# Rope in an adaLN block: the addition of its two halves moves from GpSimd to VectorE

**Profile.** How to read it: one execution, slowest core, us unless ns; L and a number is a source line. 1 busy time by engine, 2 the same in 40 slices (tenths; PEclk the granted TensorE clock), 3 DMA queues, 4 the chain that set the end, 5 groups by cost and what they waited for, 6 DMA issues and landing times.

```text
span 966.3 us, 14280 instructions
## 1 busy us (share of the span) xinstructions
PE 820.8 (85%) x3712; PEld 644.7 (67%) x3712; DVE 605.5 (63%) x1484; ACT 521.4 (54%) x1274; POOL 527.1 (55%) x425
## 2 busy tenths in 40 slices
PE   6888788887978888888988799888888797878887
PEld 3666676775757766666767677667676575657666
DVE  4757566664856474665747484746666475757676
ACT  3355655555565565655555655565555556656431
POOL 2454937374645745384636555482737464564664
PEclk9998999899999999899989999999999999989999
DMA  9735435362545346452537244543546254536501
GB/s 343 222 101 151 115 99 138 107 177 65 144 138 139 78 109 174 115 146 69 137 119 192 48 121 143 147 109 91 135 122 174 65 132 121 148 80 159 136 12 54
DMA packets 125591, 122.58 MB, mean 127 GB/s; under 512 B 10240, under 2 KB 92800, under 8 KB 123520
## 3 DMA queue, kind: packets, MB, share of 16 engines
q1 hardware_dynamic: 125568, 122.31, 46.8%
HBM read 78.23 MB, written 44.04 MB: 127 GB/s over the span
## 4 chain that ended last, share of the span: by engine, by line
PE 26%; POOL 25%; issue 20%; DVE 17%; ACT 10%; DMA 1%; DVEq 1%; POOLq 0%; SPq 0%; ACTq 0%
POOL ptlo L1001 10%; PE bank L443 9%; PE bank L445 7%; PE bank L444 7%; POOL ropeA L990 7%; POOL qklo L995 5%; ACT prob L766 3%; ACT prob L775 3%; DVE bank L1162 2%; POOL wqkvlo L982 2%; DVE ropeB L1146 2%; DVE ropeB L1148 2%; ACT ctxhi L897 2%; DVE prob L1176 1%; DVE ropeA L1144 1%
## 5 line engine op out<-in xcount | busy, mean ns | idle before, releaser
L1001 POOL TENSOR_TENSOR ptlo<-ptraw,pthi 128x512 fp32r<-128x512 f32 x160 | 202.3, 1293 | 105.5 <-ACT pthi L780 105.5
L990 POOL TENSOR_TENSOR ropeA<-ropeA,ropeB 128x512 f32<-128x512 f32 x80 | 103.2, 1290 | 177.3 <-DVE ropeB L1148 177.1
L443 PE MATMUL bank<-hThi,wqkvhi 128*128 128x512 f32 (+1 forms) x448 | 177.8, 397 | 1.4 <-DVE hTlo L1304 1.0
L445 PE MATMUL bank<-hThi,wqkvlo 128*128 128x512 f32 (+1 forms) x448 | 174.1, 389 | 0.0
L444 PE MATMUL bank<-hTlo,wqkvhi 128*128 128x512 f32 (+1 forms) x448 | 174.1, 389 | 0.0
L443 PE MATMUL bank<-wohi,ctxhi 128*128 128x512 f32 x256 | 113.2, 442 | 59.0 <-DVE ctxlo L1354 59.0
L751 ACT ACTIVATE qkhi<-ropeA 128x512 fp32r<-128x512 f32 x80 | 50.5, 631 | 199.9 <-POOL ropeA L990 199.9
L766 ACT ACTIVATE prob<-bank,negmax 128x128 f32<-128x128 f32 (+3 forms) x256 | 131.3, 523 | 47.4 <-DVE negmax L1162 47.1
L995 POOL TENSOR_TENSOR qklo<-ropeA,qkhi 128x512 fp32r<-128x512 f32 x80 | 103.3, 1292 | 62.7 <-ACT qkhi L751 62.7
L1354 DVE TENSOR_TENSOR ctxlo<-bank,ctxhi 128x256 fp32r<-128x256 f32 x128 | 48.4, 420 | 131.4 <-ACT ctxhi L897 131.4
L1162 DVE CUSTOM_DVE_ANT_0 bank<-bank,const 128x128 f32<-128x128 f32 (+3 forms) x256 | 116.9, 510 | 13.1 <-PE bank L445 12.6
(11 more groups left out here) (148 smaller groups left out, 1506.8 us busy)
## 6 DMA issues: line engine op xcount, KB each, us to landing
turned<-prob SPq DMA_DIRECT2D x256, 128.0 KB, 2.5
ptraw<-turned SPq DMA_DIRECT2D x64, 512.0 KB, 3.8
rawq<-in_Wq SPq DMA_DIRECT2D x8, 1024.0 KB, 5.6
rawo<-in_Wo SPq DMA_DIRECT2D x8, 1024.0 KB, 7.4
turned<-prob SPq DMA_DIRECT2D x128, 64.0 KB, 1.8
ptraw<-turned SPq DMA_DIRECT2D x32, 256.0 KB, 3.0
rawo<-in_wmod SPq DMA_DIRECT2D x2, 1024.0 KB, 9.8
ptraw<-in_wmod SPq DMA_DIRECT2D x2, 1024.0 KB, 9.7
```

What stands on the lines that cost most here:

```text
L443: nc.tensor.matmul(out, whi, xhi, start=start, stop=False)
L445: return nc.tensor.matmul(out, wlo, xhi, start=False, stop=stop)
L990: nc.gpsimd.tensor_tensor(ropeA[:, q, :], ropeA[:, q, :], ropeB[:, q, :], ALU.add).then_inc(s_rot, 1)
L1001: nc.gpsimd.tensor_tensor(ptlo[:, j, :], ptraw[i % 2][:, j, :], pthi[:, j, :].bitcast(F32), ALU.subtract).then_inc(s_ptlo, 1)
```

**Timings so far.**

| | before |
|---|---|
| median of 3 runs | 970.34 us (969.73 to 976.41) |
| profiled execution, its own time | 968.45 us |
| profiled span | 966.3 us |
| busy PE / PEld | 820.8 (85%) / 644.7 us (67%) |
| busy DVE | 605.5 us (63%) |
| busy POOL | 527.1 us (55%) |
| busy ACT | 521.4 us (54%) |
| chain that ended last | PE 26%, POOL 25%, issue 20%, DVE 17%, ACT 10% |
| of it by line | `ptlo` 10%, `ropeA` L990 7%, `qklo` 5%, all POOL |

**Task.**

```python
def _rope(x, pos):                      # D = 128, half = 64
    ...
    x1, x2 = (x[..., :half], x[..., half:])
    return jnp.concatenate([x1 * cos - x2 * sin, x1 * sin + x2 * cos], axis=-1)
...
q = h @ Wq + bq;  k = h @ Wk + bk;  v = h @ Wv + bv      # B=2, S=512, HID=512
q = _rope(q, pos);  k = _rope(k, pos)
scores = jnp.einsum('bgrsd,bgtd->bgrst', qg, k) / jnp.sqrt(jnp.float32(D))
probs = jax.nn.softmax(jnp.where(causal, scores, finfo.min), axis=-1)
ctx = jnp.einsum('bgrst,bgtd->bgrsd', probs, v)
x = x + ga * (ctx @ Wo + bo)
```

**Patch.** GpSimd's `rotate` goes. VectorE makes the same addition, in the same place in memory, directly behind the three operations of each rope; it waits for the last of them first. ScalarE's wait for it (`s_rot`) stays as it was, and GpSimd keeps `qk_low` in the same order among its other work.

```diff
@@ GpSimd
-                def rotate(g, b, k):
-
-                    r = rope_no(k)
-                    q = parity(b, r)
-                    pool.wait_ge(s_rope, unit(g, b) * ROPES + (r + 1))
-                    nc.gpsimd.tensor_tensor(ropeA[:, q, :], ropeA[:, q, :], ropeB[:, q, :], ALU.add).then_inc(s_rot, 1)
...
                 wlow(0, QS[2])
-                rotate(0, 0, K_)
                 wlow(0, QS[3])
                 qk_low(0, 0, K_)
                 for k in QS:
-                    rotate(0, 0, k)
                     qk_low(0, 0, k)
                 for k in (K_, QS[0]):
-                    rotate(0, 1, k)
                     qk_low(0, 1, k)
...
                     if items and items[0][2] != V_:
-                        rotate(*items[0])
                         qk_low(*items[0])
-                    if len(items) > 1:
-                        rotate(*items[1])
@@ VectorE, rope
                     nc.vector.scalar_tensor_tensor(out=ropeB[64:128, q, :], in0=bank[0:64, :], scalar=lo,
                                                    in1=sin[0:64, :], op0=ALU.add, op1=ALU.mult).then_inc(s_rope, 1)
+                    dve.wait_ge(s_rope, item + 1)
+                    nc.vector.tensor_tensor(ropeA[:, q, :], ropeA[:, q, :], ropeB[:, q, :], ALU.add).then_inc(s_rot, 1)
```

**Estimate beforehand.** TensorE, the busiest engine, was taken to bound the loop, with waits for GpSimd opening holes in it. The sum was 970.3 - 40 (waits won) + 6 (VectorE's loss), about 936 us, range 914 to 957 us.

**After the run.** Faster: a run takes 2.9% less time than it did.

The changed kernel takes 945.31 us (median of 4, 938.90 to 946.56) against 971.47 us of the kernel before in the same comparison: a ratio of 0.9705, 95% interval 0.9659 to 0.9751, so 26 us or 3% faster. The profiled execution took 938.90 us, with a span of 937.1 us; its granted clock was 0.969, where the other executions had 0.960 to 0.962.

A forecast was written before the change was run, and what follows sets the result against it.

The forecast's parts named there:

- Two thirds of the 59.4 us of waits for GpSimd are won, 40 us: In the loop, TensorE's waits for low parts of probabilities (37.7 us) and q and k (21.7 us): 40 us won.
- VectorE loses some 6 us, ahead of the context's low part: In 32 two-rope slots the first addition delays the context's low part: 11 us if all lose 0.35 us, 6 likelier.
- It ends slower if VectorE's 55 us all lie ahead of work that TensorE waits for: In the loop, VectorE's additions cost 55 us, only q and k's 21.7 us won: about 1,003 us; slower, chance 0.04.

**Why the prediction was right, and where its sum was off.**

The kernel was forecast at 936 us, within 914 to 957, and took 945.3; before it took 971.5. The direction and the mechanism were right, and the gain was 26 us instead of 34.

**The main cause.** TensorE, the busiest engine, waited for GpSimd. A slot is the work on one block of 128 query rows; four slots make a batch, and two batches a group of heads. In the third and fourth slots of a group's first batch GpSimd's operations followed each other for 26.9 us, two additions of 1.29 us in each slot among them, and behind each addition GpSimd stood still for 0.74 us while ScalarE made the high part that its next operation needs. With the additions on VectorE that stretch takes 23.6 us. TensorE's wait for the low part of q and k fell from 21.7 to 1.0 us, and that for the low part of the probabilities from 37.7 to 27.9 us: 30.5 us less. Other waits grew, so that TensorE's idle time fell by 22.1 us in all; the rest of the 29.2 us by which the profiled execution was shorter is its busy time, 7.1 us less at a slightly higher clock.

At full clock the third and fourth slots of the two batches win 4.49 us a group. Two things make it, and runs show each of them. Relieving GpSimd of two other operations a slot, with the additions left on it, won 2.0 of the 4.5 us and 2% of the time (952.2 us), all of it in the first batch. Putting 1.26 us of idle work back into GpSimd's queue for each addition, in the changed kernel, took back 1.3 of the 4.5 us (949.0 us); the other 3.2 us belong to the shorter way of a tile, in which the addition takes 0.71 us instead of 1.29 and GpSimd no longer stands still between its two operations on a tile. The two shares overlap, since both shorten one chain, and no single split of them was measured.

**"Two thirds of the 59.4 us of waits for GpSimd are won, 40 us."** Mis-sized: 30.5 us. For q and k it was 20.7 of 21.7, more than assumed. For the probabilities it was 9.8 of 37.7, and this is the term that failed. A third of that wait was never the additions' doing: in a fourth slot GpSimd writes four low parts of the probabilities, one every 1.25 us without a gap, and TensorE, which needs less for each, waits some 0.28 us ahead of each of the last three. Waits of this size add up to 12.8 us before, 13.9 us after, and 13.4 us with the addition left out altogether. What the change shortened is the wait ahead of the first of the four, from 1.68 and 1.39 us (first and second batch) to some 0.7 and 0.76. Ahead of that first low part stands the one of the last tile, and since the change this tile comes from VectorE's addition; with the addition left out the first wait was gone, and the whole wait was 17.2 us.

**"VectorE loses some 6 us, ahead of the context's low part."** The wrong place and too small. (It was half of 0.35 us in each of 32 slots; 29 slots have two ropes, as the last group projects for one batch only.) TensorE's wait for the context moved by 2.4 us (59.0 to 61.4), and without VectorE's additions it would still be 60.5. Yet leaving them out made the kernel some 22 us shorter. At full clock it was 1.74 us a group in the third and fourth slots, 1.37 of them in the fourth, where the probabilities' low parts stand behind the second rope: the 0.7 us pass on by ScalarE and GpSimd to TensorE. The forecast looked for idle time on VectorE, and much of the cost lay on the engines behind it.

**"It ends slower if VectorE's 55 us all lie ahead of work that TensorE waits for."** Not so: of 56.9 us, some 22 us reach the end.

**What the sum left out** is TensorE's clock and the ends of the kernel. 4.49 us a group would be 36 us over 8 groups if all were alike, close to the forecast of 34. The six groups in the middle of the loop took 638.1 us before and 610.6 us after, 27.5 us less, which is 6 times 4.6; there the lower clock cost about the same on both sides, but in other slots. The first group won only 2.6 us, as a slot of its second batch fell to the lower clock (14.24 us for 12.46). The last group and what follows it won 1.9 us. And the stretch ahead of the first output product grew by 2.8 us, from 78.2 to 80.9; with VectorE's additions left out it took 78.4 us. Among all kernels tried it lay between 78.1 and 84.3 us, so that this loss isn't surely the change's. The other executions after ran at 0.960 to 0.962 instead of 0.969 and took 940.7 to 946.6 us. That this is all of the difference between the profiled 938.9 and the median wasn't shown.

**What to carry to other kernels.**

Read an engine's queue by stage: GpSimd was busy 55% of the span, but in one stage its only gaps were 0.74 us for ScalarE in the middle of a tile, and there an operation taken off it is time won, until the next tile comes too late for it: of 5.2 us taken off, 3.2 were won. Before a wait is counted as won, see which part of it is the pace of the engine waited for: three of the four waits for the probabilities in a fourth slot were that, and stayed. Price the operation on the engine that gets it by what stands behind it up to the bottleneck, not by that engine's own idle time. And compare the slots at the same granted clock: halves of a change whose waits add up can still give times that don't.

**What the hardware showed beside it.**

TensorE's clock falls to the lower of its two levels (1.2 for 2.4 GHz) behind a wait. In the changed kernel's loop that is always one for the context, of 2.9 to 3.6 us, which the change hardly touches; in the kernel before it often is, as here (start us, us, instruction):

```profile
496.61 0.39 PE L444 MATMUL bank<-hTlo,wqkvhi 128*128 128x512 f32 x1
496.84 0.39 PE L445 MATMUL bank<-hThi,wqkvlo 128*128 128x512 f32 x1
500.44 0.79 PE L443 MATMUL bank<-wohi,ctxhi 128*128 128x512 f32 x1 [3.21 <-DVE ctxlo L1354]
...
501.45 0.63 PE L445 MATMUL bank<-wohi,ctxlo 128*128 128x512 f32 x1
501.88 0.63 PE L443 MATMUL bank<-wohi,ctxhi 128*128 128x512 f32 x1
```

Matmuls of one shape start 0.23 us apart ahead of the wait of 3.21 us and 0.43 us apart behind it. After the same wait the second slot of a batch took 13.49 us in one kernel (clock 1.00), 15.08 in another (0.89) and 16.13 in a third (0.81), and in the changed kernel itself it took 13.47 us in one group and 14.92 to 15.09 in the others, so that one such fall costs some 1.6 us within one kernel and up to 2.6 us between kernels, as much as the change wins in a slot. The clock also fell behind waits that the change does move: in two groups of the kernel before, behind 2.3 us for the low part of q and k (third slots of 15.90 and 15.86 us instead of 14.27), and with the additions of the second batch alone moved, behind 1.68 us for the probabilities (fourth slots of 14.0 us instead of 13.4). The Trainium skill (TensorE: Matmul & The Clock Gate, Part 1) has two states of the clock, half and full rate; the spacing agrees. Why the fall comes in one group and not in the next was not tried.

VectorE's addition and GpSimd's subtraction slow each other where they overlap. VectorE and then GpSimd, after:

```profile
514.77 0.92 DVE L1138 TENSOR_TENSOR ropeA<-ropeA,ropeB 128x512 f32<-128x512 f32 x1
```

```profile
515.10 1.74 POOL L982 TENSOR_TENSOR wqkvlo<-rawq,wqkvhi 128x512 fp32r<-128x512 f32 x1
```

The addition took 0.92 us instead of 0.69, and the subtraction that began beside it 1.74 instead of 1.29; it was so for 7 of the 80 additions. In 8 others that ran beside a subtraction for 0.3 to 0.7 us only the subtraction was longer (1.42 to 1.80 us). And GpSimd's addition of 128x128 took 0.55 to 0.63 us (means of the two runs), nearly half of the 1.29 us for four times the columns.
